# Graph attention on one Trainium2 core: 64 scatters of target sums, put ahead of the gather that reads those sums back from memory

## The chip, the cores and the metric

One program on one core of a Trainium2 chip (trn2). The core has TensorE (PE in the profile), VectorE (DVE), ScalarE (ACT), GpSimd (POOL) and SyncE (SP), each with its own queue of instructions; they meet only through semaphores. The metric is the device time of one execution in microseconds, as the median of several executions.

## What is computed

The network is a chain of six blocks on an activation of 8 x 64 x 32 x 32: a state-space block of 12 layers, a convolutional block, two attention blocks and two blocks of experts. The change lies in the fourth, a mixture of experts whose gate is a graph attention over 8,192 tokens (nodes), with 262,144 edges and one loop at each node. Of it this part matters:

```python
h = (x_flat @ W_gat).reshape(M, HEADS, NUM_EXPERTS)      # M = 8192, 4 heads, 4 experts
src = jnp.concatenate([edge_index[0], loops])
dst = jnp.concatenate([edge_index[1], loops])
a_src = (h * att_src).sum(-1)
a_dst = (h * att_dst).sum(-1)                            # the "target sums": 4 floats a node
e = jax.nn.leaky_relu(a_src[src] + a_dst[dst], negative_slope=0.2)
e_max = jax.ops.segment_max(e, dst, num_segments=M)
ee = jnp.exp(e - e_max[dst])
denom = jax.ops.segment_sum(ee, dst, num_segments=M)
alpha = ee / (denom[dst] + 1e-16)
agg = jax.ops.segment_sum(h[src] * alpha[:, :, None], dst, num_segments=M)
```

## The kernel before

`build` (L2983) calls one function for each stage. A stage consists of one or more blocks (`nc.Block()`): each engine runs its own list of instructions in it, and at a block's end all engines drain and meet, so that nothing of the next block starts before the slowest of them is through.

The edges are sorted by target at the program's start (`sort_stage`), so all edges of one node lie side by side in a row of 262,144 places. Partition p of the chip's 128 holds 2,048 of these places. While other stages run, `EndSearch` finds for each node the place at which its edges begin (`start_idx`), and fills the table `place` in memory (262,144 x 4 floats) with zeros; `places_filled` counts that.

`graph_stage` (L2349) then has two blocks.

The first block (L2391 to L2439) makes the tables of the nodes. TILES is 64: node 128 i + p is column i of partition p.
- DVE (L2420) multiplies and sums: `adst`, 4 floats for each node, in two instructions (L2433, L2434), which bring the semaphore `link` to 1 and 2; then the same for the source side, into the last 4 of the 20 columns of `row` (`link` 3 and 4), and a copy of the 16 features into `row` (L2438, `link` 5).
- SP (L2395) loads the attention vectors (`att`) and `t0`, the target of each partition's first edge. Once `link` is 5 it stores `row` to the table `node` (L2399) and `adst` to the table `target` (L2400), both counted by `rows_out`.
- POOL (L2403) sets `ad0` to zero, waits for the two loads and for `rows_out`, and gathers into `ad0` the target sums of each partition's first target, from the table `target` (L2409). It then issues 64 indirect DMAs (L2414). Scatter i takes column i of `adst` from the chip's own memory, 128 nodes of 16 bytes, and writes each node's sums to the place where its edges begin; nodes without edges have an index out of bounds and are skipped. It ends by waiting until all 65 have landed (`spread`).

```python
pool.wait_ge(rows_out, 32)
nc.gpsimd.indirect_dma_start(out=ad0[:, :], ..., in_=target_tbl, in_offset=Off(ap=t0[:, 0:1], axis=0), ...)
pool.wait_ge(places_filled, 64)
for i in range(TILES):
    nc.gpsimd.indirect_dma_start(out=place_tbl, out_offset=Off(ap=start_idx[:, i:i + 1], axis=0),
                                 in_=adst[:, i, :], ...)
```

The gather reads the table in memory that L2400 writes. The scatters read `adst` where DVE left it, and write to another table.

The second block (L2482 on) works over the edges. SP loads weights, indices and the whole table of places into `tgt` (L2491). DVE spreads the sums along each row of places with four scans (L2582), which start from `ad0`. From there on POOL gathers the rows of the source nodes from the table `node` (L2514), 2,048 indirect DMAs of 128 rows, and DVE, ACT and PE work on chunks of 32 of them.

Of the kernel before, what the change touches and what calls it, by code (L numbers as in the profile page):

```python
# [2007 lines left out]
NODES = TOK  # L2008
# [340 lines left out]
def graph_stage(nc, att_rows, feat, tables, experts, tnT_sb, y_all, x, found):  # L2349
# [9 lines left out]
    Off = bass.IndirectOffsetOnAxis  # L2359
    node_tbl, target_tbl, place_tbl, edge_tbl, carry_tbl = (  # L2360
        tables[n] for n in ("node", "target", "place", "edge", "carry"))
    scores = x["scores"]

    def whole(t):
        return t[tuple([slice(None)] * len(t.shape))]

    with ExitStack() as outer:
        def keep_sb(name, shape, dt=fp32):
            return outer.enter_context(nc.sbuf_tensor("r_" + name, shape, dt))
# [6 lines left out]
        ad0 = keep_sb("ad0", [P, HEADS_G])  # L2376


        with ExitStack() as ctx:
            def sb(name, shape, dt=fp32):  # L2380
                return ctx.enter_context(nc.sbuf_tensor("n_" + name, shape, dt))

            def sem(name):
                return ctx.enter_context(nc.semaphore("n_" + name))

            prod = sb("prod", [P, TILES, HE])
            t0 = sb("t0", [P, 1], i32)
            loaded, zeroed, link, rows_out, spread = (
                sem(n) for n in ("loaded", "zeroed", "link", "rows_out", "spread"))

            with nc.Block() as block:  # L2391
                NODE_ROWS = 5

                @block.sync
                def _(sp):  # L2395
                    sp.dma_start(whole(att), att_rows).then_inc(loaded, 16)
                    sp.dma_start(t0[:, :], x["target0"]).then_inc(loaded, 16)
                    sp.wait_ge(link, NODE_ROWS)
                    sp.dma_start(node_tbl.rearrange("(i p) f -> p i f", p=P), whole(row)).then_inc(rows_out, 16)  # L2399
                    sp.dma_start(target_tbl.rearrange("(i p) f -> p i f", p=P), whole(adst)).then_inc(rows_out, 16)  # L2400

                @block.gpsimd
                def _(pool):  # L2403
                    nc.gpsimd.memset(ad0[:, :], 0.0).then_inc(zeroed, 1)  # L2404
                    pool.wait_ge(zeroed, 1)
                    pool.wait_ge(loaded, 32)
                    pool.wait_ge(rows_out, 32)

                    nc.gpsimd.indirect_dma_start(out=ad0[:, :], out_offset=None, in_=target_tbl,  # L2409
                                                 in_offset=Off(ap=t0[:, 0:1], axis=0),  # L2410
                                                 bounds_check=NODES - 1, oob_is_err=False).then_inc(spread, 16)
                    pool.wait_ge(places_filled, 64)
                    for i in range(TILES):
                        nc.gpsimd.indirect_dma_start(out=place_tbl, out_offset=Off(ap=start_idx[:, i:i + 1], axis=0),  # L2414
                                                     in_=adst[:, i, :], in_offset=None,
                                                     bounds_check=EDGES - 1, oob_is_err=False).then_inc(spread, 16)
                    pool.wait_ge(spread, 16 * (TILES + 1))

                @block.vector
                def _(dve):  # L2420
                    V = nc.vector
                    count = [0]

                    def link_(ins):

                        ins.then_inc(link, 1)
                        count[0] += 1
                        dve.wait_ge(link, count[0])

                    dve.wait_ge(loaded, 32)  # L2430

                    def att_sum(out, at):
                        link_(V.tensor_tensor(whole(prod), whole(feat), att[:, at * HE:(at + 1) * HE].unsqueeze(1).broadcast_to([P, TILES, HE]), ALU.mult))  # L2433
                        link_(V.tensor_reduce(out, prod[:, :, :].rearrange("p i (h e) -> p i h e", h=HEADS_G), AX, ALU.add))  # L2434

                    att_sum(adst[:, :, :], 1)
                    att_sum(row[:, :, HE:ROW_T], 0)
                    link_(V.tensor_copy(row[:, :, 0:HE], whole(feat)))  # L2438
                    assert count[0] == NODE_ROWS  # L2439


        with ExitStack() as ctx:
# [11 lines left out]
            out = [sb(f"out{k}", [P, CHUNK, ROW_O]) for k in range(2)]  # L2454
# [8 lines left out]
            loaded, opened, link = sem("loaded"), sem("opened"), sem("link")  # L2463
# [174 lines left out]
        with ExitStack() as ctx:  # L2638
# [15 lines left out]
            loaded, link, pe_done, exp_done, out_done = sem("loaded"), sem("link"), sem("pe"), sem("exp"), sem("out")  # L2654
# [85 lines left out]
        with ExitStack() as ctx:  # L2740
# [14 lines left out]
            set_, link, taken, exps = sem("set"), sem("link"), sem("taken"), sem("exps")  # L2755
# [314 lines left out]
```

## Time and profile before

| what | value |
|---|---|
| median of 3 runs | 11,489.68 us (11,482.52 to 11,515.75) |
| the profiled execution, its own time | 11,510.12 us |
| its span | 11,508.3 us |
| busy PE / DVE / ACT / POOL, share of the span | 60% / 64% / 42% / 63% |
| `graph_stage`, first block, in that span | 7,693 to 7,819 us |
| `graph_stage`, second block | 7,819 to 10,412 us |

The span is cut into 40 equal slices of 288 us, and the digits give the busy share of each in tenths:

```profile
PE   0178888888888888888878979950000010000569
...
DVE  8689999999999999999992257741111111112334
ACT  0066666666666666666652236631111111110123
POOL 0078888888888888888873220017777777775037
PEclk8599999999999999999997679975555555555569
```

The first twenty slices are the state-space block. The block that the change touches lies at the border of the 27th and the 28th slice, and the edge stage in the nine slices from the 28th on, where POOL is busy to seven tenths and the others to one or two. In the trace, an indirect DMA on POOL has a duration like an instruction: it is the time in which POOL prepares it. The time to landing is listed apart.

### The profile page before, as it was taken

The numbers are of one execution on the slowest core, as the hardware profiler recorded it, in microseconds if no ns is written. First come the engines' busy times: TensorE is split into PE (matmuls) and PEld (weight loads), VectorE is DVE, ScalarE is ACT, GpSimd is POOL, SyncE is SP. The second block draws the span as 40 slices with busy tenths as digits, with TensorE's granted clock in tenths as the row PEclk, the third lists the DMA queues.
The fourth block names the chain that finished last, engine by engine and source line by source line (L and its number), as shares of the span: only waits on it lengthen the run. The fifth ranks groups of instructions, "written<-read, shape, count | busy, mean of one in ns | idle before, by whom it ended". The sixth has DMA issues, their size and how long they took to land. (4 is left out here: it accounts for less than half of the span.)

```text
span 11508.3 us, 84579 instructions
## 1 busy us (share of the span) xinstructions
PE 6869.3 (60%) x21895; PEld 2896.9 (25%) x21895; DVE 7327.9 (64%) x5584; ACT 4837.5 (42%) x5351; POOL 7215.9 (63%) x4635
## 2 busy tenths in 40 slices
PE   0178888888888888888878979950000010000569
PEld 0133333333333333333333323320000000000432
DVE  8689999999999999999992257741111111112334
ACT  0066666666666666666652236631111111110123
POOL 0078888888888888888873220017777777775037
PEclk8599999999999999999997679975555555555569
DMA  0145555555555555555551000012222222220022
GB/s 9 31 134 155 152 157 154 156 156 154 156 153 156 153 156 154 157 155 154 156 147 24 1 10 1 1 5 37 18 18 18 18 20 18 18 18 8 3 53 89
DMA packets 388258, 959.55 MB, mean 83 GB/s; under 512 B 124306, under 2 KB 159762, under 8 KB 385762
## 3 DMA queue, kind: packets, MB, share of 16 engines
q1 hardware_dynamic: 303106, 930.59, 29.2%
q0 software_dynamic: 75808, 26.27, 5.2%
q10 hardware_dynamic: 9216, 1.05, 0.1%
q8 instruction: 72, 1.18, 0.0%
q14 instruction: 56, 0.46, 0.0%
HBM read 905.24 MB, written 50.92 MB: 83 GB/s over the span
## 5 line engine op out<-in xcount | busy, mean ns | idle before, releaser
L502 POOL TENSOR_TENSOR hC<-h,Cb 128x1024 f32<-128x1024 f32 x1536 | 3610.4, 2359 | 936.5 <-DVE h L581 935.0
L581 DVE TENSOR_TENSOR_SCAN h<-dA,B_ps 128x1024 f32<-128x1024 f32 x1536 | 3512.4, 2287 | 68.1
L285 PE MATMUL y_ps<-hC,con 128*128 128x512 f32 x6144 | 2909.8, 595 | 92.5 <-DVE gz L587 56.9
L432 ACT ACTIVATE dA<-delta,negA 128x1024 f32<-128x1024 f32 x1536 | 1762.5, 1148 | 1835.6 <-DVE h L581 1835.0
L2514 POOL DMA_INDIRECT g_got<-scratch_node,g_idx x2048 | 1946.1, 950 | 614.4 <-issue 614.2
L573 DVE TENSOR_TENSOR B_ps<-dx,B_ps 128x1024 f32<-128x1024 f32 x1536 | 1856.3, 1208 | 93.2 <-PE B_ps L279 93.2
L2530 PE MATMUL g_ps_y<-g_wout,g_hid 128*128 128x64 f32 x512 | 126.2, 428 | 2248.4 <-ACT g_hid L2570 2248.4
L285 PEld LDWEIGHTS y_ps<-hC,con 128*128 128x128 f32 x6144 | 1136.9, 189 | 1127.3 <-issue 740.5
L279 PE MATMUL B_ps<-Bpart,sel 96*128 96x512 bf16 x3072 | 925.7, 383 | 676.0 <-DVE h L581 674.9
L2600 DVE TENSOR_TENSOR g_e<-g_tgt,g_got 128x128 f32<-128x128 f32 x64 | 27.1, 423 | 1759.9 <-DMA g_got<-scratch_node,g_idx 1759.9
L2554 ACT ACTIVATE g_w_ps<-g_w 128x128 f32<-128x128 f32 x64 | 18.0, 281 | 1941.2 <-DVE g_r L2615 1941.2
L2530 PEld LDWEIGHTS g_ps_y<-g_wout,g_hid 128*128 128x128 f32 x512 | 114.2, 329 | 2349.1 <-ACT g_hid L2570 2349.1
L279 PEld LDWEIGHTS B_ps<-Bpart,sel 96*128 96x128 bf16 x3072 | 234.1, 98 | 1671.3 <-DVE h L581 1409.4
L1318 ACT ACTIVATE g_both<-g_ab 128x1024 f32<-128x1024 f32 x512 | 496.7, 1023 | 247.8 <-PE g_ab L1240 247.3
L2404 POOL MEMSET r_ad<- 128x4 f32 x1 | 0.1, 101 | 918.0 <-POOLq L1443 918.0
L1376 DVE TENSOR_REDUCE g_mrow<-g_top 128x1 f32<-128x1024 f32 x256 | 313.5, 1225 | 260.3 <-PE g_top L1268 252.2
L1240 PE MATMUL g_ab<-g_query,g_key 32*128 32x512 f32 x2048 | 468.6, 635 | 9.6 <-ACT g_both L1318 9.6
L1701 POOL TENSOR_TENSOR eb_scaled<-eb_above,eb_share 64x1024 f32<-64x1024 f32 x128 | 301.1, 2352 | 126.0 <-PE eb_ps L1655 76.8
L549 POOL MEMSET start<- 128x1 f32 x1 | 0.1, 98 | 573.0 <-DMA soft<-in_selectors 573.0
L1268 PE MATMUL g_top<-g_plain,g_key 32*128 32x512 f32 x1024 | 313.0, 689 | 65.8 <-DVE g_mrow L1376 63.9
L766 POOL TENSOR_TENSOR esum<-esum,E 128x1024 f32<-128x1024 f32 x56 | 131.2, 2342 | 349.4 <-ACT E L902 349.4
L1369 DVE TENSOR_TENSOR g_E<-g_both 128x1024 f32<-128x1024 f32 x256 | 311.4, 1216 | 31.8 <-ACT g_both L1318 31.8
(470 smaller groups left out, 10158.7 us busy)
## 6 DMA issues: line engine op xcount, KB each, us to landing
Cb<-scratch_c_rows SPq DMA_DIRECT2D x3072, 256.0 KB, 3.9
g_got<-scratch_node,g_idx POOLq DMA_INDIRECT x2048
eb_share<-scratch_gate_rows SPq DMA_DIRECT2D x128, 256.0 KB, 3.4
scratch_edge<-g_out SPq DMA_DIRECT2D x64, 384.0 KB
par<-in_ssm SPq DMA_DIRECT2D x48, 395.5 KB, 5.0
scratch_c_rows<-Crow SPq DMA_DIRECT2D x96, 128.0 KB, 3.7
scratch_place<-s_zero SPq DMA_DIRECT2D x4, 1024.0 KB, 10.4
g_tgt<-scratch_place SPq DMA_DIRECT2D x1, 4096.0 KB, 20.8
```

The lines of the kernel that those rows point to most:

```text
L279: last = nc.tensor.matmul(B_ps[k % 2][:, hs], sel[:, n, :], Bpart[d][:, hs], start=True, stop=True)
L285: last = nc.tensor.matmul(y_ps[:, hs], con[:, K_ID:K_ID + P], hC[k % DEEP][:, hs], start=(k == 0), stop=(k == STEPS - 1))
L432: A(dA[k % DEEP][:, :], delta[d][:, :], ACT.Exp, scale=negA[:, n:n + 1]).then_inc(decay_ready, 1)
L502: G.tensor_tensor(hC[k % DEEP][:, :], hst[k % DEEP][:, :], Cb[k % DEEP][:, :], ALU.mult).then_inc(prod_ready, 1)
L573: V.tensor_tensor(B_ps[k % 2][:, :], dx[dir_of(k)[0]][:, :], B_ps[k % 2][:, :], ALU.mult).then_inc(dbu_ready, 1)
L581: V.tensor_tensor_scan(hst[k % DEEP][:, ::step], dA[k % DEEP][:, ::step], B_ps[k % 2][:, ::step], 0.0, ALU.mult, ALU.add).then_inc(scanned, 1)
L1240: last = M(pair_ps[h][:, halves[branch]], key[p % 3][rows, j * P:(j + 1) * P], query[p % 3][rows, halves[half]], start=True, stop=True)
L1268: last = M(top_ps[:, halves[half]], key[p % 3][rows, i * P:(i + 1) * P], plain[p % 2][rows, halves[half]], start=True, stop=True)
L1318: A(both[g % 2][:, h, :, :].rearrange("p a t -> p (a t)"), pair_ps[h][:, :], ACT.Exp).then_inc(exped, 1)
L1369: V.tensor_tensor(E[g % 4][:, :, :], both[g % 2][:, :, 0, :], both[g % 2][:, :, 1, :], ALU.max).then_inc(maxed, 1)
L1376: V.reduce_max(mrow[:, b:b + 1], top_ps[:, :], AX).then_inc(top_read, 1)
L2514: nc.gpsimd.indirect_dma_start(out=got[k][:, j, :], out_offset=None, in_=node_tbl, in_offset=Off(ap=idx[k][:, j:j + 1], axis=0)).then_inc( ...
```

## The change

In the first block, POOL's list gets another order. The scatters come first. The wait for `rows_out` and the gather of `ad0`, which needs it, come behind them. Ahead of the scatters a wait is added for the second link of DVE, with which `adst` is complete. The wait for `places_filled` moves up with them. The final wait is the same.

```diff
                     pool.wait_ge(loaded, 32)
-                    pool.wait_ge(rows_out, 32)
-
-                    nc.gpsimd.indirect_dma_start(out=ad0[:, :], out_offset=None, in_=target_tbl,
-                                                 in_offset=Off(ap=t0[:, 0:1], axis=0),
-                                                 bounds_check=NODES - 1, oob_is_err=False).then_inc(spread, 16)
                     pool.wait_ge(places_filled, 64)
+                    pool.wait_ge(link, 2)
                     for i in range(TILES):
                         nc.gpsimd.indirect_dma_start(out=place_tbl, out_offset=Off(ap=start_idx[:, i:i + 1], axis=0),
                                                      in_=adst[:, i, :], in_offset=None,
                                                      bounds_check=EDGES - 1, oob_is_err=False).then_inc(spread, 16)
+                    pool.wait_ge(rows_out, 32)
+                    nc.gpsimd.indirect_dma_start(out=ad0[:, :], out_offset=None, in_=target_tbl,
+                                                 in_offset=Off(ap=t0[:, 0:1], axis=0),
+                                                 bounds_check=NODES - 1, oob_is_err=False).then_inc(spread, 16)
                     pool.wait_ge(spread, 16 * (TILES + 1))
```

POOL's list around the first block, before (`r_ad` is `ad0`, `n_t` is `t0`, `scratch_target` and `scratch_place` are the tables `target` and `place`; waits stand in brackets):

```order
L2402 UNCONDITIONAL_BRANCH [waits barrier_Pool_Activation_PE_DVE_SP_gather]
L2404 MEMSET r_ad 128x4
L2409 DMA r_ad<-scratch_target,n_t 128x4 [waits n_rows_out,n_loaded,n_zeroed]
L2414 DMA scratch_place<-r_adst,start_idx 262144x4 [waits places_filled]
L2414 DMA scratch_place<-r_adst,start_idx 262144x4 x63
L2391 UNCONDITIONAL_BRANCH [waits n_spread]
```

The same place after the change:

```order
L2402 UNCONDITIONAL_BRANCH [waits barrier_Pool_Activation_PE_DVE_SP_gather]
L2404 MEMSET r_ad 128x4
L2410 DMA scratch_place<-r_adst,start_idx 262144x4 [waits places_filled,n_link,n_loaded,n_zeroed]
L2410 DMA scratch_place<-r_adst,start_idx 262144x4 x63
L2414 DMA r_ad<-scratch_target,n_t 128x4 [waits n_rows_out]
L2391 UNCONDITIONAL_BRANCH [waits n_spread]
```

The gather has gone behind the 64 scatters, with the wait for `rows_out`, and the first scatter has got the wait for `link`. Its line number is now L2414, and the scatters' is L2410.

DVE's list at the same place, the same before and after:

```order
L2433 TENSOR_TENSOR n_prod<-feat,r_att 128x1024 [waits n_loaded]
L2434 TENSOR_REDUCE r_adst<-n_prod 128x256 [waits n_link]
L2433 TENSOR_TENSOR n_prod<-feat,r_att 128x1024 [waits n_link]
L2434 TENSOR_REDUCE r_row<-n_prod 128x64x4 [waits n_link]
L2438 COPY r_row<-feat 128x64x16 [waits n_link]
L2391 UNCONDITIONAL_BRANCH [waits n_link]
```

Nothing moved on DVE; `r_adst` is complete with the second row, on which POOL now waits, and the third to fifth come behind that. The lists of SP, PE and ACT are the same too.

## Rows read from the trace of the kernel before

**Rows 1.** Waits, 7690 to 7860: us in total, times, longest us.
```profile
DVE g_e L2576 <- DMA g_tgt<-scratch_place: 143.6, 1, 143.6
...
POOL r_ad L2409 <- DMA scratch_target<-r_adst: 35.7, 1, 35.7
```

**Rows 2.** Timeline, 7690 to 7820: start us, duration us, engine, line, [idle before].
```profile
7697.10 1.22 DVE L2434 TENSOR_REDUCE r_adst<-n_prod 128x256 f32<-128x1024 f32 x1
7698.36 1.23 DVE L2433 TENSOR_TENSOR n_prod<-feat,r_att 128x1024 f32<-128x1024 f32 x1
...
7700.87 0.69 DVE L2438 COPY r_row<-feat 128x1024 f32<-128x1024 f32 x1
...
7702.02 8.65 SPq L2400 DMA_DIRECT2D scratch_target<-r_adst  x1
7729.22 1.03 POOL L2409 DMA_INDIRECT r_ad<-scratch_target,n_t  x1 [35.72 <-DMA scratch_target<-r_adst]
...
7811.42 0.98 POOL L2414 DMA_INDIRECT scratch_place<-r_adst,start_idx  x1 [0.30 <-issue]
...
7819.33 0.10 POOL L2507 MEMSET g_gate<- 128x5 f32 x1 [6.93 <-POOLq L2391]
```

**Rows 3.** DMA issues, 7690 to 7860: KB each, median us from issue to landing.
```profile
scratch_place<-r_adst,start_idx POOLq DMA_INDIRECT x64, 2.1
...
scratch_target<-r_adst SPq DMA_DIRECT2D x1, 128.0 KB, 26.3
...
r_ad<-scratch_target,n_t POOLq DMA_INDIRECT x1, 2.3
```

**Rows 4.** POOL's drain at the end of three blocks: duration ns, start us.
```profile
L2391 POOLq DRAIN  x1: 5355/5355/5355, 7813.7 to 7813.7; - x1
...
L2757 POOLq DRAIN  x1: 13727/13727/13727, 10587.0 to 10587.0; - x1
...
L2482 POOLq DRAIN  x1: 22732/22732/22732, 10383.2 to 10383.2; - x1
```

**Rows 5.** Groups, 7729.5 to 7812.5 and 7824 to 7845: busy, mean | idle.
```profile
L2414 POOL DMA_INDIRECT scratch_place<-r_adst,start_idx x64 | 62.6, 978 | 19.5 <-issue 19.5
...
L2514 POOL DMA_INDIRECT g_got<-scratch_node,g_idx x17 | 16.1, 948 | 5.0 <-issue 4.9
```

**Rows 6.** Busy time by stretch: granted clock, DMA share and GB/s stand last.
```profile
7702.00:7729.00 27.00, 0.00 (x0) 0.00 (x0) 0.00 (x0) 0.00 (x0) 0.00 (x0) 0.50 1.37 29
7740.00:7812.00 72.00, 0.00 (x0) 0.00 (x0) 0.00 (x0) 0.00 (x0) 54.91 (x57) 0.50 0.03 2
7824.00:7845.00 21.00, 0.00 (x0) 0.00 (x0) 0.00 (x0) 0.00 (x0) 15.84 (x17) 0.50 0.97 308
```

**Rows 7.** Timeline, 6060 to 6063, POOL and DVE in the convolution stage.
```profile
6060.80 1.28 POOL L2264 DMA_INDIRECT s_leaf<-scratch_branches,s_idx  x1 [0.30 <-issue]
...
6061.21 0.76 DVE L1052 TENSOR_SCALAR xpad<-cxc,st 128x1024 f32<-128x1024 f32 x1 [0.60 <-ACT st L965]
6062.00 1.22 DVE L1054 TENSOR_REDUCE st<-xpad 128x1 f32<-128x1024 f32 x1
6062.38 0.94 POOL L2264 DMA_INDIRECT s_leaf<-scratch_branches,s_idx  x1 [0.30 <-issue]
```

**Rows 8.** Timeline, 7845 to 7864, POOL and DVE in the edge stage.
```profile
7846.27 4.14 POOL L2514 DMA_INDIRECT g_got<-scratch_node,g_idx  x1 [0.30 <-issue]
7849.58 13.24 DVE L2582 TENSOR_TENSOR_SCAN g_tgt<-g_keep,r_ad,g_tgt 128x2048 f32<-128x2048 f32 x3
...
7859.50 4.07 POOL L2514 DMA_INDIRECT g_got<-scratch_node,g_idx  x1 [0.31 <-issue]
```

**Rows 9.** DMA packets, 7701 to 7729.
```profile
DMA packets 16416, 0.79 MB, mean 28 GB/s; under 512 B 16416, under 2 KB 16416, under 8 KB 16416
```

**Rows 10.** Timeline, the last POOL DMA of two later stages.
```profile
10397.07 0.94 POOL L2514 DMA_INDIRECT g_got<-scratch_node,g_idx  x1 [0.31 <-issue]
...
10597.90 0.99 POOL L2772 DMA_INDIRECT j_far<-scratch_carry,carry_idx  x1 [0.30 <-issue]
```

More of the change, by code:

```diff
@@ L2406, in _ @@
                     pool.wait_ge(loaded, 32)
+                    pool.wait_ge(places_filled, 64)
+                    pool.wait_ge(link, 2)
+                    for i in range(TILES):
+                        nc.gpsimd.indirect_dma_start(out=place_tbl, out_offset=Off(ap=start_idx[:, i:i + 1], axis=0),
+                                                     in_=adst[:, i, :], in_offset=None,
+                                                     bounds_check=EDGES - 1, oob_is_err=False).then_inc(spread, 16)
                     pool.wait_ge(rows_out, 32)
@@ L2411, in _ @@
                                                  bounds_check=NODES - 1, oob_is_err=False).then_inc(spread, 16)
[L2412 to L2416, printed above, removed]
                     pool.wait_ge(spread, 16 * (TILES + 1))
```

## The prediction

> **What bounds the kernel now.** I read the page's engine totals and slices first, to find the stage, and then only the stretch from 7,690 to 7,860 us. In it the view of waits [rows 1] says who is last: POOL stands 35.7 us before L2409, until the copy of the target sums (`scratch_target`) has landed, and DVE stands 143.6 us until the table of places is loaded back. The timeline [rows 2] gives the order. DVE makes the target sums first; the reduce that writes `r_adst` is the second link and ends at 7697.10 + 1.22 = 7698.32. Three more DVE instructions make the node rows and end at 7700.87 + 0.69 = 7701.56. SP then issues the two stores, and the second lands 26.3 us after its issue at 7702.02, so at 7728.32 [rows 2, 3]. POOL's gather starts at 7729.22, its 64 scatters follow, and the last of them ends at 7811.42 + 0.98 = 7812.40. No compute engine works then. The next stage's first POOL instruction stands at 7819.33, right behind POOL's drain [rows 2, 4]. So the stage's end is set by one chain: sums, rest of the rows, two stores, gather, 64 scatters, drain. The 30 us in which rows are finished and stored while POOL stands are on it.
>
> What limits the scatters matters as much. Their 64 take 62.6 us with 19.5 us of gaps called issue [rows 5], 1.28 us for each, while the DMA engines are 3% busy [rows 6] and a scatter lands in 2.1 us [rows 3]. They are bound by POOL's own issuing and not by the transfers. That is why an earlier start should count in full.
>
> **The change, part by part.** Three things move. (1) The 64 scatters no longer wait for `rows_out`. (2) They get a wait for the second link. (3) The gather of `ad0` goes behind them and keeps the wait for `rows_out`.
>
> The start. What the new wait needs is there at 7698.32. From what releases POOL to its running DMA I take 0.9 us, which is what stood between the landing at 7728.32 and the gather at 7729.22 [rows 2, 3]. The first POOL DMA then starts at 7699.22: 30.0 us earlier. The bounds of this are nothing and 0.9 us, so at most 30.9 us. The other waits of that instruction don't bind: POOL's memset and the two small loads are done before DVE makes its first product, since that waits for the same loads, and the table of places was filled in the convolution stage.
>
> The number of POOL's DMAs is the same, 65, and so is their time. Their order alone costs nothing.
>
> The new neighbour on DVE. The first two scatters now run beside the second product (7698.36 to 7699.59), a reduce and the copy (7700.87 to 7701.56) [rows 2]. Rows show that some DVE work holds up POOL's indirect DMAs: beside the scans of 4.4 us each, which read two tensors from SBUF, gathers take 4.07 to 4.14 us [rows 8] in place of 0.95 [rows 5]; beside a tensor-scalar of 0.76 us one takes 1.28 us, and beside the reduce that follows, 0.94 [rows 7]. So I take the reduce as free, and the product and the copy as able to hold a scatter. The last scan ends at 7849.58 + 13.24 = 7862.82 and its gather at 7859.50 + 4.07 = 7863.57, 0.75 us later. A scatter held by the product would then end at 7699.59 + 0.75 = 7700.34, where it would have ended at 7700.20. For the copy I take the 0.34 us by which 1.28 stands above 0.94. Rounded up, 0.6 us in all; the bounds are nothing and 1.23 + 0.69 = 1.9 us, the length of both DVE instructions.
>
> The Trainium skill (SBUF — State Buffer, section "Who interferes with whom") speaks against this overlap: an fp32 copy and a product of two SBUF operands can take the port pair that VectorE and GpSimd share, for the whole instruction. By that rule the cost here is at most the same 1.9 us, and the scans' rows agree with it.
>
> The new neighbour on the DMA engines. The two stores are 16,416 packets under 512 bytes [rows 9], and the DMA engines are full while they run (a share above 1) [rows 6]. Some twenty scatters (26.3 us / 1.28) now go in beside them. A scatter's landing will be later than 2.1 us there, but nobody waits for it before the last. The question is whether POOL can go on issuing. From 7824 to 7845 the DMA engines are 0.97 busy with loads, and POOL issues 17 gathers at 948 ns with gaps of 0.3 us, its pace of an idle stretch [rows 5, 6]. I cost this at nothing; what it costs if that fails is rivals A and B. The stores get longer by what the scatters take from them. In 72 us with scatters alone the DMA engines are 3% busy [rows 6], which is 2.2 us for 56 of them, so twenty cost under 1 us; at ten times that the stores have landed by 7740. The gather is due at 7782, so its wait is passed with 40 us to spare. SP has nothing else in this block behind the second store.
>
> The end. The last DMA is now a gather, which lands in 2.3 us against 2.1 [rows 3]: 0.2 us. Then comes POOL's drain, 5.36 us from 7813.7, ending 6.65 us after the last DMA's end [rows 2, 4]. I keep it, but it isn't constant. In two later stages where a gather is last it ends 1.8 us after that one's end (10587.0 + 13.73 against 10598.89) and 7.9 us (10383.2 + 22.73 against 10398.01) [rows 4, 10]. So the end may come 4.85 us earlier or 1.25 us later.
>
> The sum: 30.0 - 0.6 - 0.2 = 29.2 us less. Everything behind 7819 waits for this stage's end and moves forward as it is. The profiled execution took 11,510.1 us (a span of 11,508.3 us and 1.8 us around it) and would take 11,480.9. It lies 20.4 us above the median of the runs; no term of the sum depends on that, so 11,489.68 - 29.2 = **11,460.5 us**, 0.25% less. With the unknown terms at their bounds: 30.0 - 1.9 - 0.2 - 1.25 = 26.65 us at least and 30.9 + 4.85 = 35.75 us at most, so 11,453.9 to 11,463.0.
>
> **The rivals.**
> (A) POOL runs into a full queue. With the DMA engines full of small writes, the descriptors that POOL makes don't drain, and after a few scatters it is stopped until the stores are through. For it: the stretch in which POOL kept its pace had the large packets of loads beside it, not thousands of small writes. Against it: 17 gathers went through there without a sign of a limit. If six scatters got in, the change would save 6 x 1.28 = 7.7 us: 11,482.0 us.
>
> (B) Slower than before: the stores and the scatters, both small writes to memory, hold each other up. As the price of a scatter I take the slowest pace that POOL shows for any reason, 4.07 + 0.30 = 4.37 us [rows 8, 5], which is 3.09 us more than 1.28. The head start of 30.0 us is used up after 9.7 such scatters, that is, if the stores, stretched by the scatters, last over 42.4 us instead of 26.3. Were they to last twice as long (52.6 us), 12 scatters would lose 37.1 us: 11,489.7 + 7.1 = 11,496.8 us. Against it: twenty scatters bring 2,560 small rows of their own to the stores' 16,416 packets, which doesn't double anything.
>
> (C) The change doesn't do what it says: another wait of the first scatter comes last, POOL starts no earlier, and the swap changes nothing. That is 11,489.7 us. What was said of memset, loads and fill leaves little for it.
>
> **How the numbers follow.** The forecast (26.65 to 35.75 us saved) gets 0.86, A 0.07, B 0.03, C 0.04. A measurement of this kernel can tell about 0.3% from no change, that is 34.5 us, and the likeliest saving is 5 us short of it. The three runs of before lie between 7.2 us below and 26.1 us above their median, so the median of new runs can carry the result over that bound either way. I give that three in ten: faster 0.30, within 0.67, slower 0.03. The range starts from 11,453.9 to 11,463.0, goes down by 10 us for the spread of the runs, and up to A's 11,482, which covers that spread on the other side: 11,444 to 11,482.
>
> **What would show it.** In the changed kernel's trace the first scatter (L2410) should start near 7699.2, and the 64 run at 978 ns with gaps of 0.30 us, the first two longer by some tenths. The last should end near 7781.7 and the gather (L2414) start near 7782.0, with no DMA named as what it waited for. POOL's drain should end near 7790, the next stage's first instruction stand right behind, and DVE's wait for the places shrink from 143.6 to about 114 us. Wrong would be scatters of several us while the stores run (A or B, told apart by when the stores land), a wait of POOL before L2414, or a drain that ends at another distance from the last DMA. What would put the time off with each step right is the spread of the runs, as large as the effect itself.

## The result, and the profile after

| | before | after |
|---|---|---|
| median of 20 runs | 11,506.63 us (11,482.52 to 11,520.66) | 11,479.20 us (11,453.18 to 11,496.32) |
| ratio of the runs | | 0.9979, 95% interval 0.9973 to 0.9986 |
| span of the profiled execution | 11,508.3 us | 11,476.8 us |
| end of the `r_adst` reduce to the next block's first POOL instruction | 121.0 us | 91.3 us |

The kernel is faster by 0.21%, between 0.14% and 0.27%. The median of before from 20 runs lies 17 us above the one from three that the prediction started from; the time of 11,479.2 us is 18.7 us above the forecast of 11,460.5, of which 17 us have the same reason. In the profiled block the change does what it says. The timeline of after shows the same places as [rows 2] (start us, duration us, engine, line, in brackets the idle time before):

```profile
7702.01 1.22 DVE L2434 TENSOR_REDUCE r_adst<-n_prod 128x256 f32<-128x1024 f32 x1
7703.27 1.22 DVE L2433 TENSOR_TENSOR n_prod<-feat,r_att 128x1024 f32<-128x1024 f32 x1
7704.17 1.22 POOL L2410 DMA_INDIRECT scratch_place<-r_adst,start_idx  x1 [5.77 <-DVE r_adst L2434]
...
7705.69 1.00 POOL L2410 DMA_INDIRECT scratch_place<-r_adst,start_idx  x1 [0.30 <-issue]
7705.78 0.69 DVE L2438 COPY r_row<-feat 128x1024 f32<-128x1024 f32 x1
...
7706.94 9.83 SPq L2400 DMA_DIRECT2D scratch_target<-r_adst  x1
7707.00 0.98 POOL L2410 DMA_INDIRECT scratch_place<-r_adst,start_idx  x1 [0.31 <-issue]
...
7785.26 0.98 POOL L2410 DMA_INDIRECT scratch_place<-r_adst,start_idx  x1 [0.31 <-issue]
7786.54 1.05 POOL L2414 DMA_INDIRECT r_ad<-scratch_target,n_t  x1 [0.30 <-issue]
...
7794.57 0.10 POOL L2507 MEMSET g_gate<- 128x5 f32 x1 [6.98 <-POOLq L2391]
```

The sums are complete at 7702.01 + 1.22 = 7703.23. The first scatter starts at 7704.17, 0.94 us later, beside the second product. The third one (7707.00) already runs at 0.98 us while SP issues the second store (7706.94). The last ends at 7786.24, and the gather follows after the usual gap of 0.30 us called issue: no DMA is named, so its wait had been passed. POOL's drain is the same 5355 ns as in [rows 4]:

```profile
L2391 POOLq DRAIN  x1: 5355/5355/5355, 7789.0 to 7789.0; - x1
```

The DMA issues of the stretch (KB each, median us to landing), to be read against [rows 3]:

```profile
scratch_place<-r_adst,start_idx POOLq DMA_INDIRECT x64, 2.1
...
scratch_node<-r_row SPq DMA_DIRECT2D x1, 640.0 KB, 15.4
...
scratch_target<-r_adst SPq DMA_DIRECT2D x1, 128.0 KB, 31.4
...
r_ad<-scratch_target,n_t POOLq DMA_INDIRECT x1, 2.2
```

The second store lands 31.4 us after its issue, where [rows 3] has 26.3: at 7738.3, 48 us before the gather is due. So the stores lie wholly under the scatters. Below, the time that the scatters give to hide them, from the first store's issue to the gather, is called the cover. The busy time by stretch (columns as in [rows 6], the DMA share ahead of the last number):

```profile
7702.00:7729.00 27.00, 0.00 (x0) 0.00 (x0) 4.36 (x4) 0.00 (x0) 19.04 (x20) 0.50 1.46 29
7729.00:7745.00 16.00, 0.00 (x0) 0.00 (x0) 0.00 (x0) 0.00 (x0) 12.34 (x13) 0.50 0.45 5
7745.00:7780.00 35.00, 0.00 (x0) 0.00 (x0) 0.00 (x0) 0.00 (x0) 26.59 (x28) 0.50 0.03 2
```

While the stores run, the share is 1.46 and POOL keeps issuing; from 7745 on it is the 0.03 of scatters alone. And DVE's wait for the table of places is 112.5 us in place of the 143.6 of [rows 1]:

```profile
DVE g_e L2576 <- DMA g_tgt<-scratch_place: 112.5, 1, 112.5
```

### The profile page after: what moved, and what is told of

It is laid out like the page before. It is cut to its first block and busy times, and to the rows that moved or that the text cites. A ratio compares the mean times of both kernels' runs of the same rounds, so it can differ in the third digit from the quotient of the medians.

```text
span 11476.8 us, 84580 instructions
## 1 busy us (share of the span) xinstructions
PE 6870.6 (60%) x21895; PEld 2898.7 (25%) x21895; DVE 7327.7 (64%) x5584; ACT 4837.8 (42%) x5351; POOL 7219.1 (63%) x4635
## 5 line engine op out<-in xcount | busy, mean ns | idle before, releaser
L573 DVE TENSOR_TENSOR B_ps<-dx,B_ps 128x1024 f32<-128x1024 f32 x1536 | 1856.3, 1209 | 89.9 <-PE B_ps L279 89.9
L2600 DVE TENSOR_TENSOR g_e<-g_tgt,g_got 128x128 f32<-128x128 f32 x64 | 27.1, 423 | 1762.4 <-DMA g_got<-scratch_node,g_idx 1762.4
```

What stands on the lines that cost most here:

```text
L573: V.tensor_tensor(B_ps[k % 2][:, :], dx[dir_of(k)[0]][:, :], B_ps[k % 2][:, :], ALU.mult).then_inc(dbu_ready, 1)
```

## The experiments

All stretches below run from the end of the reduce that writes `r_adst` to POOL's first memset of the next block, so that nothing outside this block is in them. Experiments one to eight are read from one profiled execution each. Their total times are not compared, since two executions of one kernel can differ by as much as the change brings (27.9 us, see below).

**One: the order without the head start.** The wait for the stores is put back in front of the scatters; the gather stays behind them.

```diff
                     pool.wait_ge(places_filled, 64)
+                    pool.wait_ge(rows_out, 32)
                     pool.wait_ge(link, 2)
```

> The changed kernel with POOL's wait for rows_out put back in front of the scatters; the gather stays behind them. So this has the new order without the head start. I measure the stretch from the end of the reduce that writes r_adst to POOL's first memset of the next block: 121.0 us in before, 91.3 us in after. Theory (the head start is all of it): 121.0 us, within 0.3. Rival (the place of the gather counts too, through the landing of the last DMA or the length of the drain): shorter or longer than 121.0 by 1 to 5 us, since drains of other blocks end 1.8 to 7.9 us after the last DMA.

The stretch was 126.9 us: 36.59 us to the first scatter, 83.22 us for the 65 DMAs and a tail of 7.12 us. So the order alone gains nothing: POOL's 65 DMAs took 83.18 us in before [rows 2], and the tail 6.93, so the gather's new place cost 0.2 us and not the 1 to 5 of the rival. But I had expected 121.0, and the 5.9 us more lie where I had not looked: in the second store, with nothing beside it (DMA issues, us to landing last).

```profile
scratch_target<-r_adst SPq DMA_DIRECT2D x1, 128.0 KB, 31.9
```

It took 31.9 us, as long as in after with the scatters beside it. So 26.3 us was not a fixed price, and the next two runs measure it again.

**Two and three: the kernel before, profiled twice more.**

> The kernel before, unchanged, profiled once more. In the first profile of before its two stores took 26.3 us from the second one's issue to landing, with nothing beside them; with the scatters beside them 31.4 us in after; but in the order-only kernel they took 31.9 us with nothing beside them. Theory S (the stores' time varies from execution to execution, whatever runs beside it): anything from 26 to 37 us, and the stretch from the sums to the next block is 94.7 us more than it. Rival T (26.3 us is the undisturbed time, and scatters lengthen it): 26 to 27 us and a stretch of 121.

> The same once more, for the spread. S: a value that differs from the other profiles of before by more than 2 us. T: 26 to 27 us.

POOL's wait for the store (us in total, times, longest) in the first and in the second repeat, to be held against the 35.7 of [rows 1]:

```profile
POOL r_ad L2409 <- DMA scratch_target<-r_adst: 39.8, 1, 39.8
```

```profile
POOL r_ad L2409 <- DMA scratch_target<-r_adst: 39.6, 1, 39.6
```

The stores took 30.4 and 30.2 us, and the stretches were 125.1 and 124.8 us against 121.0. So the profile on which the prediction rests was a short one. Over four executions with nothing beside it the second store took 26.3, 30.2, 30.4 and 31.9 us. With scatters beside it, it took 31.4 to 34.9 us in six profiles of the changed order with one pair of stores (after, its repeat, and four experiments). Rival T's fixed 26 to 27 us is out, but theory S is not all of it either. The store's time varies by itself by some 5 us, and with scatters beside it the mean is about 4 us higher (33.9 against 29.7, from six and four executions whose ranges just overlap). Nobody waits for those 4 us. What the change saves is the time without them: 29.7 us against the first profile, 33.8 and 33.5 us against the others, 32.3 us on the mean of the three.

**Four: the scatters wait for the fifth link.**

```diff
-                    pool.wait_ge(link, 2)
+                    pool.wait_ge(link, 5)
```

> The changed kernel with the scatters' wait at DVE's fifth link in place of the second, so they start when the two stores do and no DVE work runs beside them. Theory: the head start shrinks by the three DVE instructions (3.24 us), the first scatter starts 0.94 us after the copy's end and takes 1.01 us in place of 1.22: the stretch is 91.3 + 3.2 - 0.2 = 94.3 us. Rival (the DVE neighbours cost what the early start brings): within 1 us of 91.3.

The stretch was 94.4 us, 3.05 us more than after. The timeline:

```profile
7703.89 0.69 DVE L2438 COPY r_row<-feat 128x1024 f32<-128x1024 f32 x1
...
7705.52 1.02 POOL L2410 DMA_INDIRECT scratch_place<-r_adst,start_idx  x1 [9.02 <-DVE r_row L2438]
...
7795.73 0.10 POOL L2507 MEMSET g_gate<- 128x5 f32 x1 [6.98 <-POOLq L2391]
```

The scatter starts 0.94 us after the copy's end at 7704.58 and takes 1.02 us, not 1.22. So the three DVE instructions of head start bring 3.24 us, and being beside the product costs 0.2 us of it.

**Five: more DVE work beside the scatters.**

```diff
                     assert count[0] == NODE_ROWS
+                    for _ in range(12):
+                        link_(V.tensor_copy(whole(prod), whole(feat)))
+                    for _ in range(12):
+                        link_(V.tensor_tensor(whole(prod), whole(feat), att[:, HE:2 * HE]..., ALU.mult))
+                    for _ in range(8):
+                        link_(V.tensor_reduce(prod[:, :, 0:HEADS_G], feat[:, :, :]..., AX, ALU.add))
```

> The changed kernel with more DVE work behind the fifth link, beside the scatters, writing only a scratch tile: 12 fp32 copies of 128x1024 (0.7 us each), then 12 products of two SBUF tensors (1.23 us each), then 8 reduces (1.22 us). Nothing waits for it. Theory P (copies and products hold a scatter until they end, reduces don't): scatters take 1.0 to 1.7 us beside the copies, 1.2 to 2.2 us beside the products, and 0.98 beside the reduces; some 6 x 0.35 + 9 x 0.6 = 7.5 us in all, so a stretch of 99 us. Rival (only the product holds, as the traces of after could be read, where the scatter beside the copy took 1.00 us): 0.98 beside the copies, and a stretch of 96 to 97 us. Third: nothing holds, 91.3 us.

The stretch was 93.0 us, only 1.65 us over after. No theory had that. The timeline:

```profile
7712.07 8.71 DVE L2441 COPY n_prod<-feat 128x1024 f32<-128x1024 f32 x12
...
7713.92 1.15 POOL L2410 DMA_INDIRECT scratch_place<-r_adst,start_idx  x1 [0.30 <-issue]
7715.37 1.15 POOL L2410 DMA_INDIRECT scratch_place<-r_adst,start_idx  x1 [0.30 <-issue]
...
7720.81 15.19 DVE L2443 TENSOR_TENSOR n_prod<-feat,r_att 128x1024 f32<-128x1024 f32 x12
7721.20 1.69 POOL L2410 DMA_INDIRECT scratch_place<-r_adst,start_idx  x1 [0.30 <-issue]
7723.20 0.98 POOL L2410 DMA_INDIRECT scratch_place<-r_adst,start_idx  x1 [0.30 <-issue]
7724.48 0.98 POOL L2410 DMA_INDIRECT scratch_place<-r_adst,start_idx  x1 [0.30 <-issue]
...
7736.03 10.00 DVE L2445 TENSOR_REDUCE n_prod<-feat 128x256 f32<-128x1024 f32 x8
7737.31 0.98 POOL L2410 DMA_INDIRECT scratch_place<-r_adst,start_idx  x1 [0.30 <-issue]
```

Copies do hold the scatters: 1.15 us in place of 0.98. The one that starts just after the first product does takes 1.69 us. But the ten behind it, with products beside them all along, take 0.98, as do those beside the reduces. The periods suggest why that can be. Two copies take 2 x 8.71 / 12 = 1.45 us, and the scatters beside them start 1.45 us apart (7713.92 to 7715.37): by an even division of the 8.71 us, an estimate, each starts some 0.4 us into a copy and is held. A product takes 15.19 / 12 = 1.27 us, and the scatters start 1.28 us apart: by the same estimate each starts 0.0 to 0.1 us ahead of a product. In after, the scatter that started 0.09 us ahead of the copy was not held either. So what a scatter pays seems to go by where in the DVE instruction it starts. Since 1.28 us is also the scatters' own pace, the ten free ones may owe that to the product's length, and no run with another length was made. DVE itself loses nothing: 1.27 us for each product here, against 1.26 in before, with no scatter beside it, from the second product's start at 7698.36 to the next reduce's at 7699.62. That POOL waits for DVE is measured; that it is for a port is the Trainium skill's rule (SBUF — State Buffer, section "Who interferes with whom"). Its pairs agree with these rows (copy and product hold, reduce doesn't), though the same section also tells of a probe in which a product held up no DMA; here one took 1.69 us beside it. A full wait for each scatter, as I had multiplied it out, does not agree.

**Six and seven: two and four pairs of stores.** The further pairs write the same rows to a part of memory that is written again later, and the gather waits for all. Shown for four pairs; with two the range is (1, 2) and the wait 64.

```diff
                     sp.dma_start(target_tbl.rearrange(...), whole(adst)).then_inc(rows_out, 16)
+                    for k in range(1, 4):
+                        part = edge_tbl[k * NODES:(k + 1) * NODES, :].rearrange("(i p) f -> p i f", p=P)
+                        sp.dma_start(part[:, :, 0:ROW_T], whole(row)).then_inc(rows_out, 16)
+                        sp.dma_start(part[:, :, ROW_T:ROW_O], whole(adst)).then_inc(rows_out, 16)
...
-                    pool.wait_ge(rows_out, 32)
+                    pool.wait_ge(rows_out, 128)
```

> The changed kernel with the two stores issued twice, the second pair into another part of memory that is written again later, and the gather waiting for all four. In after the stores took 31.4 us with the scatters beside them, 26.3 us without. Theory (POOL keeps its pace beside any number of small writes, and the cover is 80 us long): the four land 58 to 65 us after the issue, still before the last scatter ends, and the stretch stays at 91.3 us within 0.3; all scatters from the third on take 0.98 us. Rival (POOL is stopped once enough of its descriptors wait behind the stores; twenty scatters were too few to show it): scatters of over 1.5 us appear after the 25th or so, and the stretch is over 95 us.

> The changed kernel with four pairs of stores. In the kernel with two pairs all had landed some 64 us after the first store's issue, scatters landed after 10 us in place of 2.1, and POOL's pace did not change. Theory (only the gather's wait can end the cover): the four pairs take some 120 to 130 us, POOL's 64 scatters still take 0.98 us each and end 83 us after their start, and then POOL stands before the gather for some 40 us: a stretch of 125 to 140 us. Rival (POOL is stopped by its own descriptors waiting behind the stores): scatters of several us before the last one.

With two pairs the stretch was 91.4 us, with four 126.8. The 64 scatters as a group (busy us, mean ns, idle before) with two pairs and with four:

```profile
L2414 POOL DMA_INDIRECT scratch_place<-r_adst,start_idx x64 | 62.9, 982 | 25.0 <-issue 19.2 <-DVE r_adst L2438 5.8
```

```profile
L2414 POOL DMA_INDIRECT scratch_place<-r_adst,start_idx x64 | 62.8, 982 | 25.0 <-issue 19.2 <-DVE r_adst L2438 5.8
```

They are the same to 0.1 us, and the same as in an idle stretch [rows 5] but for the 0.2 us of the product: POOL's pace stays, though with two pairs a scatter lands after 10 us in place of 2.1 (DMA issues of that kernel):

```profile
scratch_place<-r_adst,start_idx POOLq DMA_INDIRECT x63, 10.1
...
scratch_edge<-r_row SPq DMA_DIRECT2D x1, 640.0 KB, 41.4
...
scratch_edge<-r_adst SPq DMA_DIRECT2D x1, 128.0 KB, 36.3
```

The last pair of two landed at about 7772, 16 us before the gather was due. With four pairs the stores outlast the cover, and the wait is back, before the gather (POOL's wait in that kernel):

```profile
POOL r_ad L2418 <- DMA scratch_edge<-r_adst: 35.7, 1, 35.7
```

So stores of 64 us (two pairs) are covered and stores of 115 us (four pairs, where I had expected 120 to 130) are not. In both timelines the gather is due 80 us after the first store's issue, and what is over is paid one for one: 126.8 us is 35.4 us more than after, and 115 less 80 is 35. Rivals A and B are out for this kernel: there is no sign of a full queue with scatters issued beside DMA engines at a share of 1.69 (two pairs, 7709 to 7772) and 1.65 (four pairs, 7712 to 7825).

**Eight: the last wait goes to SP.** It leaves the end of POOL's list and stands behind SP's two stores.

```diff
-                    pool.wait_ge(spread, 16 * (TILES + 1))
+                    sp.wait_ge(spread, 16 * (TILES + 1))
```

> The changed kernel with the last wait (all 65 DMAs landed) taken from POOL and given to SP, so that POOL's drain is queued before the DMAs are through, as in three other blocks of this kernel. In before, after and all variants so far the drain takes 5355 ns from the passed wait. Theory D1 (the drain's 5.36 us is a fixed time from POOL's last DMA, and overlaps the landing once POOL doesn't wait): the tail from the last DMA's end to the next block shrinks from 6.98 to about 5.5 us, the stretch to 89.9. D2 (it is as in the block where it ended 1.8 us after the last DMA): 3 us of tail, stretch 87.3. D3 (it costs 5.36 us after the landing in any case): 6.98 and 91.3 us.

The drain now stands in the queue early, and the next block starts 5.62 us after the last DMA's end (7779.24) in place of 6.98; the stretch is 90.0 us.

```profile
7778.19 1.05 POOL L2415 DMA_INDIRECT r_ad<-scratch_target,n_t  x1 [0.30 <-issue]
...
7784.86 0.10 POOL L2507 MEMSET g_gate<- 128x5 f32 x1 [5.62 <-POOLq L2391]
```

```profile
L2391 POOLq DRAIN  x1: 20826/20826/20826, 7763.8 to 7763.8; - x1
```

It ends at 7763.8 + 20.83 = 7784.63, 5.39 us behind POOL's last DMA, nearly the 5.36 us that it takes alone. That agrees with D1 (I had expected 89.9 us): a fixed time from POOL's last DMA, which overlaps the landing if nothing keeps it back. The 1.8 and 7.9 us in two other blocks [rows 4, 10] do not fit, and stay open.

**Nine and ten: the changed kernel again, and a version with both small gains.** The second has the wait at SP, and in the next block the index loads ahead of the weights.

```diff
+                    for k in range(GOTS):
+                        sp.dma_start(idx[k][:, :], ...).then_inc(idx_here[k], 16)
                     for dst, given in zip((win, wout, b1, b2), experts):
                         sp.dma_start(whole(dst), given).then_inc(w_loaded, 16)
-                    for k in range(GOTS):
-                        sp.dma_start(idx[k][:, :], ...).then_inc(idx_here[k], 16)
```

> The changed kernel, unchanged, timed once more on the chip on which the next kernel runs. In its block it saves 29.7 us against the first profile of before and 33.8 and 33.5 us against the two later ones, in which the stores took 30.4 and 30.2 us in place of 26.3. Theory (nothing is given back outside the block; the stages ahead and behind differ by up to 29 us from execution to execution, whatever the kernel): a stretch of 91.3 us within 0.3, and a ratio of 0.9971 to 0.9975, inside an interval that is several hundredths of a per cent wide on each side. Rival (part of the gain is given back elsewhere, as 24 us between the medians of 20 runs against 32 us in the block could be read): the other stages longer than in the profiles of before by the same 5 to 8 us, the edge stage above 2,600 us.

> The changed kernel with the wait for the 65 DMAs given to SP (measured: a tail of 5.62 us in place of 6.98) and, in the second block, the four index loads issued ahead of the weight loads, since POOL's first gather waits for the first of them. Theory: the stretch is 90.0 us; the first node gather starts some 2.4 us after POOL's memset in place of 4.3; together 3.2 us less than the changed kernel, a ratio to before of 0.9969 to 0.9973. Rival (DVE's wait for the table of places comes last, and it is loaded after both groups anyway): POOL's gathers start earlier, yet the edge stage is no shorter.

The changed kernel: a stretch of 91.3 us, and 0.9969 of before (0.9958 to 0.9981, 7 runs against 14). The other version: 0.9972 (0.9960 to 0.9983), which can't be told from it. Its timeline shows both gains in place:

```profile
7797.01 1.05 POOL L2415 DMA_INDIRECT r_ad<-scratch_target,n_t  x1 [0.31 <-issue]
7803.66 1.77 SPq L2486 DMA_DIRECT2D g_idx<-scratch_src  x4
7803.68 0.10 POOL L2507 MEMSET g_gate<- 128x5 f32 x1 [5.62 <-POOLq L2391]
...
7805.80 1.00 POOL L2514 DMA_INDIRECT g_got<-scratch_node,g_idx  x1
```

The stretch is 89.95 us, and POOL's first node gather starts 2.1 us after the memset in place of 4.3. DVE's first sum over gathered rows (L2600), for which both the places and the first gathers must be there, waits for the gathers and not for the places:

```profile
7859.86 0.42 DVE L2600 TENSOR_TENSOR g_e<-g_tgt,g_got 128x128 f32<-128x128 f32 x1 [13.47 <-DMA g_got<-scratch_node,g_idx]
```

That is 56.2 us behind the memset; in before, after and their repeats it is 58.1 to 59.4. From that memset to the first load of the stage behind the edges it is 2,591.1 us against 2,593.6 in the repeat of after, and 2,593.2 to 2,599.4 in the other profiles of before and after. So the rival (the places come last anyway) does not fit, though the 2.5 us rest on one profile. Together 3.9 us, 0.03%, by the traces alone. It is the best version tried, but no timed run shows it.

## Why the prediction was right or wrong

**What bounds the block: right.** The order alone did nothing, the head start all. POOL issued at 1.28 us for each scatter, at a DMA share of 0.03 and at one of 1.69.

**The start: right in the time from release to DMA, too small in what it replaces.** 0.94 us from the sums to the first scatter against 0.9. But the 30.0 us of head start came from one execution, in which the stores took 26.3 us. Two more executions give 34.95 - 0.94 = 34.0 and 33.8 us. Of all terms this is the one that was mis-sized, by up to 4 us, more than all the others together. My range had no bound for it, because I took a DMA's duration in one trace for a constant.

**DVE beside the scatters: right in kind, too large.** 0.6 us predicted; the 65 DMAs took 83.42 us against 83.18, so 0.24. The product cost 0.21 us and the copy nothing, perhaps because the second scatter started 0.09 us ahead of it.

**The stores beside the scatters: right.** POOL's pace is unchanged, the second store took 5 us longer than in the profile of before, and 48 us were left before the gather was due, against the 40 that I had reckoned with.

**The end: right.** Tail 6.98 against 6.93, where I had 0.2 us more. The wide bounds for the drain were not needed in this block: it was 5355 ns in every variant with the wait at POOL except the one with four pairs, where it was 5360.

**The sum.** 29.2 us predicted for the block, 29.7 measured against the same profile, 32.3 against the mean of three. That the time lies inside my range of 11,444 to 11,482 is partly luck: it is 2.8 us from the upper end, which I had set by rival A, and the error that took it there, the 17 us between a median of three runs and one of twenty, has nothing to do with A.

**The step that failed** is the one from the saving to the verdict: "a measurement of this kernel can tell about 0.3% from no change, that is 34.5 us". I took that from three runs that lay 33 us apart, and made "within 0.3%" the likeliest outcome. A spread of single runs is not what a median of many can resolve. With 20 runs of each kernel the interval is 0.07% to either side, a quarter of my bound, and a change of 0.21% stands clear of no change. A saving of 0.25%, found in a block where every term was read from rows, should have been forecast as faster. The size was inside 0.3%, as said, but what I made of it, no change to be seen, was wrong.

**Where the spread of the runs comes from** can be read too. The two repeats of before differ by 27.9 us in their spans (11,487.8 and 11,515.7), and their stretches in the changed block by 0.3. Busy time in the convolution stage, the first 620 us of it, in the one and in the other (the granted clock stands ahead of the DMA share):

```profile
6040.00:6660.00 620.00, 517.32 (x1584) 208.15 (x1584) 158.75 (x175) 137.10 (x243) 201.59 (x128) 0.72 0.08 11
```

```profile
6040.00:6660.00 620.00, 538.22 (x1575) 217.12 (x1576) 138.91 (x164) 133.98 (x241) 201.88 (x129) 0.70 0.08 13
```

1,584 matmuls take 517.3 us at a mean granted clock of 0.72, which is 327 ns each, and 1,575 take 538.2 us at 0.70, which is 342 ns. From the table's fill to this block's start, that is the convolution and attention stages, it is 1,635.8 us in one and 1,663.2 in the other. That is nearly all of the 27.9 us. In the first profile of before and in after the matmuls of this window take 537.5 and 540.5 us at 0.70, and the two stages 1,655.8 and 1,662.5 us; in the repeat of after it is 529.3 us at 0.71, and 1,647.0 us. So over five executions of two kernels the time of these stages goes with the granted clock, a mean between its two levels of 1.2 and 2.4 GHz, which is not granted alike each time. No run here sets that clock, so it is read off and not tested. The block of the change has no TensorE work and stays at 0.50 throughout [rows 6].

**Is anything given back?** In the block 32.3 us go, by the first set of runs 24 (16 to 31), by the second 36 (22 to 48). All that is outside the block (from POOL's first memset in it to the one behind it) sums to 11,382.4, 11,357.8 and 11,385.9 us in the profiles of before, and to 11,380.5 and 11,369.9 us in those of after: the means are 11,375.4 and 11,375.2. With three and two profiles that differ by up to 28 us, these means alone could hide a loss of several us. But nearly all of that spread lies ahead of the block, where both kernels do the same. Behind the block, where a loss would have to show, it is 3,689.0, 3,686.6 and 3,683.4 us in before and 3,682.2 and 3,683.9 us in after. So no loss shows elsewhere. The intervals of both sets hold the block's 32 us or come within 2 us of it, and that the first set lies lower I can't explain beyond the spread.

## What to carry to other kernels

Put work that is bound by its issuing engine ahead of a wait that it doesn't need, and check that it lasts longer than what it has to hide: here 64 indirect DMAs of 1.28 us hid stores of 31 to 35 us, and hid 64 us of them in an experiment. Read a term that is a transfer's duration from more than one execution, or give it bounds. And size what a measurement can tell by the number of runs that it will have, not by the distance of a few single ones: otherwise a well-founded 0.25% is called nothing.

## What the runs showed of the hardware that I had not expected

- The same two stores of 16,416 small packets, with nothing beside them, took 26.3 to 31.9 us from the second one's issue to its landing, in four executions.
- POOL issued 64 indirect DMAs at 0.98 us each with the DMA engines at a share of 1.69 and a landing after 10 us in place of 2.1: nothing in those 64 pushed back on it.
- DVE work that holds POOL's indirect DMAs does so less than its busy time suggests: they took 1.15 us beside back-to-back copies, 0.98 us beside back-to-back products after one of 1.69 us.
- POOL's drain at the block's end took 5.36 us from the passed wait, when all 65 DMAs had landed, and without that wait it ended 5.39 us after the last DMA's end: the wait for the landing only added to it.
